# An inverse by exp(-ln) and a Newton step in place of a reciprocal, with new orders and banks, in a fused attention and expert layer

## The chip, the cores and the metric

The kernel runs on one core of a Trainium2 chip. The metric is the device time of one execution in microseconds, the median of several runs.

## What is computed

The input x has 8 sequences of 512 rows of 128. Each row is layer-normalised to xn, and the result is x + attention(xn) + experts(xn). Cut to what matters here:

```python
# attention: linear, with a running sum over the 512 rows of a sequence
q, k, v = split(rms_norm(xn) @ w_qkv.T)
q, k = rms_norm(q), rms_norm(k)
w = cumsum(exp(k)); kv = cumsum(exp(k) * v)
y = sigmoid(q) * kv / (w + 1e-6)
u, g = split(y @ w_swiglu.T)
attention = xn + (u * silu(g)) @ w_out.T
# experts: the two best of 8 for each row, 64 slots per expert in each sequence
probs = softmax(xn @ w_router)
dispatch = one_hot(slot of the row in its expert)       # sequence, row, expert, slot
h = gelu((dispatch^T xn) @ wi)                          # tanh form of gelu
experts = (probs * dispatch) @ (h @ wo)
```

In the kernel sigmoid(q) * kv / w is kv / (w * (1 + exp(-q))); this product w * (1 + exp(-q)) is `den`, its inverse `rden`.

## The kernel before

**Tiling.** Four rounds take two sequences each, g = 0 and 1, of four tiles of 128 rows, j = 0 to 3. The attention part needs cumulative sums along the rows, so exp(k), exp(k) * v and exp(-q) are turned by PE (`turn_w`, `turn_kv`, `turn_eq`: four f32 transposes into one PSUM bank each) and VectorE scans along the free dimension (`sum_w`, `sum_kv`). Precise products are made of f16 halves: hi * hi + lo * hi + hi * lo (`HALVES`).

**Stages.** The front of a pair a is: load x, `statistics` and `mean_var` (VectorE), `variance`, `deviation` (GpSimd), `normalise_x` (VectorE), `high_x`, `low_x` (GpSimd), a transposing DMA, `project` (eight, each three matmuls into a bank) and `route` (PE), `copy_qkv` (ScalarE), `mean_squares`, `rms` (GpSimd), `exp_qk` (ScalarE); and for the experts `copy_logits`, `choose_first`, `choose_second` (VectorE), `counts_before` (GpSimd), `positions` (PE), `count`, `slots`, `place` (VectorE), which end in the 0/1 matrix `D`. `softmax` (VectorE) and `halves_p` (GpSimd) make the gates' columns. The back of a pair b is: turns, `dispatch` (four, of the rows' halves with `D`), `gates`, `weigh_v` (exp(k) * v on GpSimd), the scans, `denominator`, `invert`, `mix`, `y_high`, `y_low` (VectorE), `swiglu` (PE), `tanh_gate` (ScalarE), `gate_v`, `gate_u` (VectorE), `attention_out` (PE), and for the experts `copy_ein` (ScalarE), `expert_up` (8), `gelu` (8), `expert_down` (4, two experts each), `eo_high`, `eo_low` (VectorE), then `combine` (PE) and `finish` (VectorE) and the store. A middle round does the back of b = a - 1 together with the front of a; there are three of them, a first round with a front only and a last one with a back only.

**What sets the order.** Each engine has one queue, written out by hand in `first_round`, `middle_round` and `last_round` of its block. Whatever waits holds up all that comes after it on its engine. The eight PSUM banks are given by tables (`PROJ_B`, `TW_B`, `HID_B` and so on); in front of each write to a bank PE waits for the last reader of what was there, so these waits follow from the tables and the orders.

**Lines that the change touches:** `statistics` (803), `denominator` (929), `invert` (938), `mix` (947), `round_wi` (1142), `add_x` (1195).

```python
803                     i = nc.vector.bn_stats(stats[:, t], xs[:, t])
...
929                 nc.vector.scalar_tensor_tensor(out=den[:], in0=bank[TQ_B[g]][:], scalar=1.0, in1=wsum[:],
930                                                op0=ALU.add, op1=ALU.mult).then_inc(den_ready[g], 1)
...
938                 nc.vector.reciprocal(rden[:], den[:]).then_inc(rden_ready[g], 1)
...
947                 nc.vector.tensor_tensor(y[:], kvsum[:], rden[:], ALU.mult).then_inc(y_ready[g], 1)
...
1142                nc.gpsimd.tensor_scalar(wi_hi[:, e], wi_sb[:, e], 0.0, 1.0, ALU.add, ALU.mult).then_inc(wi_hi_ready, 1)
...
1195                nc.gpsimd.tensor_tensor(res[:, n], xs[:], xn[:], ALU.add).then_inc(res_ready, 1)
```

The load of x for a pair waits until `normalise_x` and `add_x` of the pair before have read the buffer. SP's queue holds, in a middle round: both loads of x, both transposes of x, the store of g = 0, the transpose of `D` (which also waits for both parts of `combine`), the store of g = 1. ScalarE's tables are loaded where a function needs another set: gelu and tanh share one, exp has another.

## Time and profile before

| | |
|---|---|
| median of 3 runs | 178.64 us (177.67 to 178.65) |
| profiled execution, its time | 177.02 us |
| profiled execution, span from first to last instruction | 175.3 us |
| busy: PE, VectorE, ScalarE, GpSimd | 143.0, 148.3, 97.5, 88.3 us |
| mean granted clock of PE | 0.978 |

Times in the rows are from the span's start. Matmuls are pipelined: a group's start to the next group's start says what it costs, its own duration is longer by the pipe.

### The profile page before, as it was taken

How to read it: one execution, taken by the hardware profiler on the slowest of the kernel's cores; microseconds unless marked ns; L12 is line 12 of the kernel's file. 1: busy time of each engine (PE TensorE's matmuls, PEld its weight loads, DVE VectorE, ACT ScalarE, POOL GpSimd, SP SyncE). 2: the span in 40 equal slices, each digit the busy share in tenths (PEclk: the TensorE clock that was granted, in tenths of full speed). 3: DMA queues.
4: the chain of work that ended last, by engine and by line, in shares of the span. 5: the costliest groups of instructions: out<-in, count | busy, mean ns of one | idle time of the engine just before them, and what ended most of it. 6: DMA issues, size and time to landing. Idle time of an engine off the chain costs nothing.

```text
span 175.3 us, 4874 instructions
## 1 busy us (share of the span) xinstructions
PE 143.0 (82%) x1758; PEld 110.1 (63%) x1758; DVE 148.3 (85%) x324; ACT 97.5 (56%) x331; POOL 88.3 (50%) x134
## 2 busy tenths in 40 slices
PE   0303961998989999997889999996889999999991
PEld 0201321658857689686666696895656886888781
DVE  1583868899999999998999999999998899999541
ACT  2301887096425995974039995941287959642200
POOL 4389579980698348402892745208954393000000
PEclk9999996599999999999999999999999999999999
DMA  5876870922023002970060009910360039100003
GB/s 144 267 276 121 263 219 2 214 65 84 4 49 70 4 4 72 216 198 0 4 120 0 4 0 199 240 48 0 77 50 0 4 94 218 52 4 0 0 4 120
DMA packets 36471, 15.38 MB, mean 88 GB/s; under 512 B 25440, under 2 KB 34400, under 8 KB 36448
## 3 DMA queue, kind: packets, MB, share of 16 engines
q1 hardware_dynamic: 36448, 15.08, 36.4%
q8 instruction: 14, 0.23, 0.5%
q14 instruction: 9, 0.07, 0.1%
HBM read 6.69 MB, written 2.10 MB: 50 GB/s over the span
## 4 chain that ended last, share of the span: by engine, by line
POOL 34%; issue 34%; PE 14%; DVE 11%; ACT 2%; DMA 2%; POOLq 1%; DVEq 0%; SPq 0%; ACTq 0%
DVE xn L821 7%; POOL rqk L1207 7%; POOL kv L1213 6%; POOL res L1195 5%; POOL rstd L1154 4%; PE bank L492 3%; PE bank L513 3%; POOL rms_xn L1176 3%; PE bank L537 2%; DMA xs<-in_L_attn_x_dram 2%; POOL wi_hi L1142 2%; PE bank L422 1%; PE bank L528 1%; POOL before L1238 1%; PE bank L349 1%
## 5 line engine op out<-in xcount | busy, mean ns | idle before, releaser
L513 PE MATMUL bank<-wo_sb,hid 128*64 128x128 f32 x512 | 31.5, 275 | 6.2 <-DVE eo_lo L996 6.2
L513 PEld LDWEIGHTS bank<-wo_sb,hid 128*64 128x64 f32 x512 | 27.8, 137 | 9.0 <-ACT hid L701 4.5
L349 PE MATMUL bank<-w_in,xnT 128*128 128x384 f16 x96 | 22.9, 368 | 9.0 <-issue 7.9
L701 ACT ACTIVATE hid<-bank 128x512 f32<-128x512 f32 x32 | 18.8, 602 | 17.9 <-PE bank L492 17.4
L661 ACT ACTIVATE sq<-bank 128x128 f32<-128x128 f32 x64 | 17.3, 284 | 19.2 <-PE bank L349 18.9
L938 DVE RECIPROCAL rden<-den 128x512 f32<-128x512 f32 x8 | 26.7, 3337 | 0.0
L679 ACT ACTIVATE eqw<-qkv,rqk 128x128 f32<-128x128 f32 x64 | 19.6, 388 | 12.0 <-POOL rqk L1207 12.0
L492 PE MATMUL bank<-ein_hi,wi_hi 128*128 128x128 f16 x128 | 22.8, 220 | 1.2 <-ACT hid L701 1.0
L492 PE MATMUL bank<-ein_lo,wi_hi 128*128 128x128 f16 x128 | 22.7, 219 | 0.0
L492 PE MATMUL bank<-ein_hi,wi_lo 128*128 128x128 f16 x128 | 22.7, 219 | 0.0
L349 PEld LDWEIGHTS bank<-w_in,xnT 128*128 128x128 f16 x96 | 8.7, 104 | 18.5 <-issue 15.2
L1213 POOL TENSOR_TENSOR kv<-eqw,qkv 128x512 f32<-128x512 f32 x8 | 12.4, 1553 | 13.4 <-ACT eqw L679 13.4
L447 PE MATMUL bank<-D,xh 128*128 128x512 f16 x64 | 16.3, 397 | 0.0
L821 DVE TENSOR_SCALAR xn<-xs,mv,rstd 128x128 f32<-128x128 f32 x32 | 13.2, 483 | 2.6 <-POOL rstd L1154 2.3
L492 PEld LDWEIGHTS bank<-ein_hi,wi_hi 128*128 128x128 f16 x128 | 12.5, 98 | 3.8 <-issue 1.5
L537 PE MATMUL bank<-eo_hi,DT 128*128 128x128 f16 x128 | 14.7, 219 | 0.0
L537 PE MATMUL bank<-eo_lo,DT 128*128 128x128 f16 x128 | 14.7, 219 | 0.0
L1147 POOL TENSOR_SCALAR var_eps<-mv 128x8 f32<-128x8 f32 x4 | 0.8, 204 | 25.6 <-DVE mv L812 25.6
L661 ACT ACTIVATION_READ_ACCUMULATOR sq<-bank 128x1 f32 x64 | 13.6, 214 | 0.0
L1207 POOL TENSOR_TENSOR rqk<-msq,minus_half 128x8 f32<-128x8 f32 x8 | 13.2, 1650 | 0.6
L492 PEld LDWEIGHTS bank<-ein_hi,wi_lo 128*128 128x128 f16 x128 | 12.5, 98 | 0.7
L663 ACT ACTIVATE qkv<-bank 128x256 f32<-128x256 f32 x32 | 12.8, 398 | 0.0
(108 smaller groups left out, 342.9 us busy)
## 6 DMA issues: line engine op xcount, KB each, us to landing
xs<-in_L_attn_x_dram SPq DMA_DIRECT2D x8, 256.0 KB, 3.3
wi_sb<-in_L_ffn_wi_dram SPq DMA_DIRECT2D x1, 2048.0 KB, 10.0
out_dram<-out_sb SPq DMA_DIRECT2D x8, 256.0 KB, 2.3
wq_rows<-in_L_attn_w_qkv_dram SPq DMA_DIRECT2D x1, 192.0 KB, 3.4
ws_rows<-in_L_attn_w_swiglu_dram SPq DMA_DIRECT2D x1, 128.0 KB, 3.1
xnT<-xh SPq DMA_TRANSPOSE x8, 3.0
wo_rows<-in_L_attn_w_out_dram SPq DMA_DIRECT2D x1, 64.0 KB, 3.4
DT<-D SPq DMA_TRANSPOSE x4, 7.8
```

Of the source, the lines that this page charges most:

```text
L349: mm = pe.matmul(bank[PROJ_B[g][j]][:, 0:QKV], xnT[g][:, x_half, j * P:(j + 1) * P], w_in[:, w_half], start=(i == 0), stop=(i == 2))
L447: mm = pe.matmul(bank[EIN_B[g][m]][:], xh[:, g, m, j, :], D[:, g * J + j].rearrange("p e c -> p (e c)"), start=(j == 0), stop=(j == J - 1))
L492: mm = pe.matmul(bank[HID_B[e]][:, f], (wi_hi, wi_lo)[w_half][:, e, f], (ein_hi, ein_lo)[in_half][:, e].rearrange("p g c -> p (g c)"), sta ...
L513: mm = pe.matmul(bank[EO_B[ep]][a * C:(a + 1) * C, g * H:(g + 1) * H], hid[(2 * ep + a) % 4][:, k, g, :], wo_sb[:, 2 * ep + a, k, :], star ...
L537: mm = pe.matmul(bank[ACC_B[g]][:, j * P:(j + 1) * P], DT[:, g * J + j, ep, :], half[:, ep, g, :], start=False, stop=(ep == EP - 1 and i = ...
L661: nc.scalar.activation(sq[g][:, j, i], b[:, i * H:(i + 1) * H], ACT.Square, scale=float(H) ** -0.5, accum_out=ssq[g][:, j, i:i + 1])
L679: i = nc.scalar.activation(eqw[g][:, j, m], qkv[g][:, j, m * H:(m + 1) * H], ACT.Exp, scale=rqk[g][:, j, m:m + 1])
L701: nc.scalar.activation(hid[e % 4][:].rearrange("p k g c -> p (k g c)"), bank[HID_B[e]][:], ACT.Gelu_apprx_tanh).then_inc(hid_ready, 1)
L821: i = nc.vector.tensor_scalar(xn[:, t], xs[:, t], mv[:, t, 0:1], rstd[:, t:t + 1], ALU.subtract, ALU.mult)
L938: nc.vector.reciprocal(rden[:], den[:]).then_inc(rden_ready[g], 1)
L1207: nc.gpsimd.tensor_tensor(rqk[g][:].rearrange("p j n -> p (j n)"), msq[g][:].rearrange("p j n -> p (j n)"), minus_half[:], ALU.pow).then_i ...
L1213: nc.gpsimd.tensor_tensor(kv[g][:], eqw[g][:, :, 1], qkv[g][:, :, 2 * H:3 * H], ALU.mult).then_inc(kv_ready[g], 1)
```

## The change

VectorE's reciprocal (`invert`) goes. ScalarE computes `lden` = ln(den) and `rden` = exp(-lden) from one table set that has both; VectorE computes `nt` = den * rden and `ya` = kvsum * rden, and `y` = (nt - 2) * ya, one Newton step with its sign turned. To match, the two halves of the transposed w_swiglu are stored with scale -1. The kernel now places all table loads itself. `statistics` runs per sequence, each after its own load. The rounding of wi goes from GpSimd to ScalarE. GpSimd has one order for all rounds, with `add_x` behind `weigh_v` of g = 0. SP loads w_swiglu and w_out after wi. All banks and most places in the queues of PE, ScalarE and VectorE are new, and the waits on banks with them. The diff, cut to its core:

```diff
-        LOGITS_B, POS_B, GATE_B = 3, 3, 3
-        PROJ_B = ((0, 4, 0, 4), (0, 4, 0, 4))
-        TW_B, TKV_B, TQ_B = (1, 1), (2, 2), (0, 0)
-        U_B, V_B = (1, 1), (2, 2)
-        EIN_B = ((7, 4), (5, 6))
-        HID_B = (5, 6, 5, 6, 5, 6, 5, 6)
-        EO_B = (7, 7, 7, 7)
-        ACC_B = (5, 6)
+        LOGITS_B, POS_B, GATE_B = 4, 5, 0
+        PROJ_B = ((2, 6, 0, 3), (5, 6, 1, 6))
+        TW_B, TKV_B, TQ_B = (6, 5), (4, 3), (1, 6)
+        U_B, V_B = (7, 2), (2, 4)
+        EIN_B = ((0, 3), (7, 2))
+        HID_B = (7, 2, 4, 7, 1, 3, 3, 5)
+        EO_B = (5, 4, 1, 0)
+        ACC_B = (7, 4)
...
             def first_round():
                 load_x(0, 1)
                 load_x(0, 0)
-                load_w_gate()
                 load_w_in()
                 load_wi()
+                load_w_gate()
                 transpose_x(0, 0)
                 transpose_x(0, 1)
                 load_wo()
@@ -269,8 +275,8 @@
 
             def middle_round(a):
                 b = a - 1
+                load_x(a, 0)
                 load_x(a, 1)
-                load_x(a, 0)
                 transpose_x(a, 0)
...
                 elif e == 2:
+                    pe.wait_ge(kvsum_ready[0], n + 1)
+                elif e == 3:
                     pe.wait_ge(hid_ready, nth(n, E, 0))
-                elif e == 3:
-                    pe.wait_ge(hid_ready, nth(n, E, 1))
                 elif e == 4:
-                    pe.wait_ge(hid_ready, nth(n, E, 2))
+                    pe.wait_ge(den_ready[0], n + 1)
                 elif e == 5:
-                    pe.wait_ge(hid_ready, nth(n, E, 3))
+                    pe.wait_ge(kvsum_ready[1], n + 1)
                 elif e == 6:
-                    pe.wait_ge(hid_ready, nth(n, E, 4))
+                    pe.wait_ge(hid_ready, nth(n, E, 5))
                 elif e == 7:
-                    pe.wait_ge(hid_ready, nth(n, E, 5))
+                    pe.wait_ge(eo_lo_ready, nth(n, EP, 0))
...
             def middle_round(a):
                 b = a - 1
+                dispatch(b, 1, 0)
+                dispatch(b, 0, 0)
                 turn_w(b, 0)
                 turn_eq(b, 0)
-                dispatch(b, 1, 0)
+                dispatch(b, 1, 1)
                 turn_kv(b, 0)
-                dispatch(b, 1, 1)
-                dispatch(b, 0, 0)
+                turn_w(b, 1)
                 dispatch(b, 0, 1)
                 gates(b)
-                turn_w(b, 1)
+                turn_eq(b, 1)
+                expert_up(b, 0)
                 turn_kv(b, 1)
-                expert_up(b, 0)
                 expert_up(b, 1)
                 expert_up(b, 2)
+                expert_up(b, 3)
                 expert_down(b, 0)
-                expert_up(b, 3)
                 expert_up(b, 4)
-                turn_eq(b, 1)
+                expert_down(b, 1)
                 expert_up(b, 5)
-                expert_down(b, 1)
                 swiglu(b, 0)
                 expert_up(b, 6)
                 expert_down(b, 2)
+                expert_up(b, 7)
+                attention_out(b, 0)
                 project(a, 0, 0)
-                expert_up(b, 7)
                 project(a, 0, 1)
                 project(a, 0, 2)
                 route(a)
-                attention_out(b, 0)
-                project(a, 0, 3)
                 project(a, 1, 0)
                 swiglu(b, 1)
                 project(a, 1, 1)
+                project(a, 0, 3)
                 expert_down(b, 3)
                 project(a, 1, 2)
-                project(a, 1, 3)
                 positions(a)
                 attention_out(b, 1)
+                project(a, 1, 3)
                 combine(b, 0)
                 combine(b, 1)
 
...
+            def round_wi(e):
+                act.wait_ge(wi_in, 16)
+                nc.scalar.activation(wi_hi[:, e], wi_sb[:, e], ACT.Copy).then_inc(wi_hi_ready, 1)
...
+            def log_den(n, g):
+                act.wait_ge(den_ready[g], n + 1)
...
+                nc.scalar.activation(lden[:], den[:], ACT.Ln).then_inc(lden_ready[g], 1)
+
+            def inverse_den(n, g):
+                act.wait_ge(lden_ready[g], n + 1)
...
+                nc.scalar.activation(rden[:], lden[:], ACT.Exp, scale=-1.0).then_inc(rden_ready[g], 1)
...
             def first_round():
+                load_exp_ln()
                 copy_w_in()
+                round_wi(0)
+                round_wi(1)
+                round_wi(2)
+                round_wi(3)
                 copy_w_gate()
+                round_wi(4)
                 copy_qkv(0, 0, 0)
+                round_wi(5)
                 copy_qkv(0, 0, 1)
+                copy_qkv(0, 1, 0)
+                exp_logits(0)
                 copy_qkv(0, 0, 2)
-                exp_logits(0)
+                copy_qkv(0, 1, 1)
                 copy_qkv(0, 0, 3)
-                copy_qkv(0, 1, 0)
-                copy_qkv(0, 1, 1)
                 copy_qkv(0, 1, 2)
+                round_wi(6)
+                copy_qkv(0, 1, 3)
+                round_wi(7)
                 exp_qk(0, 0)
-                copy_qkv(0, 1, 3)
                 exp_qk(0, 1)
 
             def middle_round(a):
@@ -721,27 +774,35 @@
                 copy_ein(b, 1, 0)
                 copy_ein(b, 0, 0)
                 copy_ein(b, 1, 1)
+                log_den(b, 0)
                 copy_ein(b, 0, 1)
+                inverse_den(b, 0)
+                load_gelu_tanh()
                 gelu(b, 0)
                 gelu(b, 1)
                 gelu(b, 2)
                 gelu(b, 3)
+                load_exp_ln()
+                log_den(b, 1)
+                inverse_den(b, 1)
+                load_gelu_tanh()
                 gelu(b, 4)
                 gelu(b, 5)
                 tanh_gate(b, 0)
                 gelu(b, 6)
+                gelu(b, 7)
                 copy_qkv(a, 0, 0)
                 copy_qkv(a, 0, 1)
                 copy_qkv(a, 0, 2)
-                gelu(b, 7)
-                copy_qkv(a, 0, 3)
                 copy_qkv(a, 1, 0)
                 tanh_gate(b, 1)
                 copy_qkv(a, 1, 1)
+                copy_qkv(a, 0, 3)
+                load_exp_ln()
+                exp_logits(a)
+                copy_qkv(a, 1, 2)
+                copy_qkv(a, 1, 3)
                 exp_qk(a, 0)
-                copy_qkv(a, 1, 2)
-                exp_logits(a)
-                copy_qkv(a, 1, 3)
                 exp_qk(a, 1)
 
             def last_round():
@@ -749,13 +810,20 @@
                 copy_ein(3, 0, 0)
                 copy_ein(3, 1, 1)
                 copy_ein(3, 0, 1)
+                log_den(3, 0)
+                inverse_den(3, 0)
+                load_gelu_tanh()
                 gelu(3, 0)
                 gelu(3, 1)
                 gelu(3, 2)
                 gelu(3, 3)
-                tanh_gate(3, 0)
+                load_exp_ln()
+                log_den(3, 1)
+                inverse_den(3, 1)
+                load_gelu_tanh()
...
+            def den_by_inverse(n, g):
+                dve.wait_ge(rden_ready[g], n + 1)
...
+                nc.vector.tensor_tensor(nt[:], den[:], rden[:], ALU.mult).then_inc(nt_ready[g], 1)
+
+            def first_mix(n, g):
+                dve.wait_ge(rden_ready[g], n + 1)
+                dve.wait_ge(kvsum_ready[g], n + 1)
...
-                nc.vector.reciprocal(rden[:], den[:]).then_inc(rden_ready[g], 1)
+                nc.vector.tensor_tensor(ya[:], kvsum[:], rden[:], ALU.mult).then_inc(ya_ready[g], 1)
 
             def mix(n, g):
-                dve.wait_ge(rden_ready[g], n + 1)
-                dve.wait_ge(kvsum_ready[g], n + 1)
+                dve.wait_ge(nt_ready[g], n + 1)
+                dve.wait_ge(ya_ready[g], n + 1)
...
-                nc.vector.tensor_tensor(y[:], kvsum[:], rden[:], ALU.mult).then_inc(y_ready[g], 1)
+                nc.vector.scalar_tensor_tensor(out=y[:], in0=nt[:], scalar=-2.0, in1=ya[:],
+                                               op0=ALU.add, op1=ALU.mult).then_inc(y_ready[g], 1)
...
@@ -1034,34 +1112,37 @@
                 sum_w(b, 0)
                 denominator(b, 0)
                 sum_kv(b, 0)
-                invert(b, 0)
+                sum_w(b, 1)
                 copy_gates(b)
+                den_by_inverse(b, 0)
+                first_mix(b, 0)
+                denominator(b, 1)
                 mix(b, 0)
+                statistics(a, 0)
                 y_high(b, 0)
-                sum_w(b, 1)
+                statistics(a, 1)
+                mean_var(a)
+                sum_kv(b, 1)
                 y_low(b, 0)
-                statistics(a)
-                mean_var(a)
                 eo_high(b, 0)
-                sum_kv(b, 1)
-                eo_low(b, 0)
                 normalise_x(a, 0)
                 normalise_x(a, 1)
+                gate_v(b, 0)
+                eo_low(b, 0)
                 eo_high(b, 1)
-                denominator(b, 1)
+                gate_u(b, 0)
+                eo_high(b, 2)
+                first_mix(b, 1)
+                den_by_inverse(b, 1)
                 eo_low(b, 1)
-                gate_v(b, 0)
-                invert(b, 1)
-                eo_high(b, 2)
-                gate_u(b, 0)
                 mix(b, 1)
                 y_high(b, 1)
+                y_low(b, 1)
                 copy_logits(a)
-                y_low(b, 1)
                 choose_first(a)
-                eo_low(b, 2)
                 choose_second(a)
                 gate_v(b, 1)
+                eo_low(b, 2)
                 gate_u(b, 1)
                 eo_high(b, 3)
                 eo_low(b, 3)
...
-            def middle_round(a):
+            def first_round(a):
                 variance(a)
                 deviation(a)
                 square_of_xn(a)
@@ -1283,19 +1335,18 @@
                 high_x(a, 1)
                 low_x(a, 1)
                 rms_of_xn(a)
-                add_x(a)
+                counts_before(a)
                 mean_squares(a, 0)
                 rms(a, 0)
-                counts_before(a)
-                weigh_v(a, 0)
                 mean_squares(a, 1)
                 rms(a, 1)
                 halves_p(a)
+                weigh_v(a, 0)
+                add_x(a)
                 weigh_v(a, 1)
 
-            first_round()
-            for a in range(1, PAIRS):
-                middle_round(a)
+            for a in range(0, PAIRS):
+                first_round(a)
```

## Rows read from the trace of the kernel before

**Rows 1.** Page, parts 1 and 2: engines' busy time; granted clock in 40 slices.

```profile
PE 143.0 (82%) x1758; PEld 110.1 (63%) x1758; DVE 148.3 (85%) x324; ACT 97.5 (56%) x331; POOL 88.3 (50%) x134
...
PEclk9999996599999999999999999999999999999999
```

**Rows 2.** PE, PEld, VectorE, ScalarE, GpSimd busy (and counts): a round, the last stretch.

```profile
71.00:107.50 36.50, 33.29 (x438) 26.71 (x437) 34.30 (x78) 23.55 (x82) 19.27 (x28) 1.00 0.32 71
...
148.80:172.50 23.70, 22.75 (x324) 19.68 (x324) 18.52 (x31) 7.10 (x11) 0.00 (x0) 1.00 0.08 24
```

**Rows 3.** Groups by line and shape, VectorE: busy us, mean ns, idle before.

```profile
L938 DVE RECIPROCAL rden<-den 128x512 f32<-128x512 f32 x8 | 26.7, 3337 | 0.0
...
L947 DVE TENSOR_TENSOR y<-kvsum,rden 128x512 f32<-128x512 f32 x8 | 5.5, 683 | 0.1
```

**Rows 4.** Timeline of PE, one round: start us, us, instructions, idle before.

```profile
68.42 0.61 PE L373 MATMUL bank<-ident,eqw 128*128 128x128 f32 x4
...
70.16 0.60 PE L389 MATMUL bank<-ident,kv 128*128 128x128 f32 x4
70.59 2.75 PE L447 MATMUL bank<-D,xh 128*128 128x512 f16 x12
73.19 0.94 PE L460 MATMUL bank<-pcols,D 128*128 128x4 f16 x32
73.99 0.63 PE L373 MATMUL bank<-ident,eqw 128*128 128x128 f32 x4
...
83.92 1.97 PE L513 MATMUL bank<-wo_sb,hid 128*64 128x128 f32 x32 [1.94 <-DVE eo_lo L996]
...
90.66 0.66 PE L349 MATMUL bank<-w_in,xnT 128*128 128x384 f16 x3
...
91.83 0.65 PE L349 MATMUL bank<-w_in,xnT 128*128 128x384 f16 x3
...
93.15 0.74 PE L319 MATMUL bank<-w_router,xnT 128*128 128x8 f16 x24
93.75 1.14 PE L528 MATMUL bank<-w_back,s 128*128 128x128 f32 x8
94.73 1.14 PE L349 MATMUL bank<-w_in,xnT 128*128 128x384 f16 x6
95.70 1.46 PE L422 MATMUL bank<-y,w_gate 128*128 128x512 f16 x6
97.00 0.65 PE L349 MATMUL bank<-w_in,xnT 128*128 128x384 f16 x3
...
105.25 0.50 PE L373 MATMUL bank<-ident,eqw 128*128 128x128 f32 x3
```

**Rows 5.** Timeline of SP's queue, between two rounds.

```profile
68.67 4.83 SPq L252 DMA_TRANSPOSE DT<-D  x1
...
74.22 1.14 SPq L225 DMA_DIRECT2D xs<-in_L_attn_x_dram  x2
```

**Rows 6.** Timeline of VectorE: two rows of the start, two of a round.

```profile
27.16 2.28 DVE L897 TENSOR_TENSOR D<-prio,slot 128x4096 f16<-128x4096 f16 x1
...
31.45 1.75 DVE L796 TENSOR_TENSOR wi_lo<-wi_sb,wi_hi 128x512 f16<-128x512 f32 x1 [0.79 <-POOL wi_hi L1142]
...
79.52 1.64 DVE L803 BATCH_NORM_STATS2 stats<-xs 128x6 f32<-128x128 f32 x8 [0.67 <-DMA xs<-in_L_attn_x_dram]
...
83.89 3.28 DVE L821 TENSOR_SCALAR xn<-xs,mv,rstd 128x128 f32<-128x128 f32 x8
```

**Rows 7.** Timeline of ScalarE: last exponentials of the start, first table switch.

```profile
35.01 2.45 ACT L679 ACTIVATE eqw<-qkv,rqk 128x128 f32<-128x128 f32 x8 [4.01 <-POOL rqk L1207]
...
39.40 1.28 ACT L701 ACT_TABLE_LOAD   x1
40.70 1.08 ACT L701 ACTIVATE hid<-bank 128x512 f32<-128x512 f32 x2
```

**Rows 8.** Timeline of GpSimd: one product beside VectorE's work.

```profile
66.17 2.01 POOL L1213 TENSOR_TENSOR kv<-eqw,qkv 128x512 f32<-128x512 f32 x1 [2.45 <-ACT eqw L679]
```

More of the change, by code:

```diff
@@ L104, in layer @@
         den = sb("den", [P, T])
+        lden = sb("lden", [P, T])
+        nt = sb("nt", [P, T])
+        ya = sb("ya", [P, T])
         rden = sb("rden", [P, T])
@@ L617, in last_round @@
                 expert_up(3, 5)
-                turn_kv(3, 1)
+                swiglu(3, 0)
                 expert_up(3, 6)
                 expert_down(3, 2)
-                attention_out(3, 0)
                 expert_up(3, 7)
@@ L624, in last_round @@
                 expert_down(3, 3)
+                attention_out(3, 0)
                 attention_out(3, 1)
@@ L1009, in first_round @@
             def first_round():
-                statistics(0)
+                statistics(0, 1)
+                statistics(0, 0)
                 mean_var(0)
+                rest_w_in()
                 normalise_x(0, 0)
                 normalise_x(0, 1)
-                rest_w_in()
                 rest_wi(0)
+                rest_wi(1)
+                rest_wi(2)
                 rest_w_gate()
-                rest_wi(1)
+                rest_wi(3)
+                rest_wi(4)
                 copy_logits(0)
```

241 lines of the change are left out of this document (120 added, 121 removed).

## The prediction

> **What bounds the kernel now.** I began with parts 1 and 2 of the page: VectorE is busy 148.3 us and PE 143.0 us of a span of 175.3 us, and the granted clock is full nearly everywhere [rows 1]. Neither share tells which of them rules, so I cut the span at the ends of combine. The three inner rounds are alike; one runs from 68.42 to 105.25, 36.83 us [rows 4]. In such a stretch VectorE works 34.30 of 36.50 us and PE 33.29 [rows 2]. The timelines then tell who waits: PE stands 1.94 us before one expert_down because VectorE has not written eo_lo [rows 4], while VectorE's longest idle time in a round is 0.67 us, for x [rows 6]. So VectorE's queue sets the round, with PE only some 10% behind it. In the last 23.70 us PE works 22.75 and is the bound itself [rows 2]. At the start the chain is mixed: VectorE finishes D at 29.44 [rows 6], but the second group's exponentials stand 4.01 us for GpSimd and end at 37.46 [rows 7].
>
> The profiled execution took 177.02 us, 1.6 us less than the median of 178.64. I make the sum against 177.02 and add 1.6 at the end.
>
> **The mix, on VectorE and ScalarE.** A reciprocal takes 3.34 us and goes, twice a round. The product nt = den * rden and the product ya = kvsum * rden come in its place; both have the shape and operands of the old y, 0.68 us [rows 3]. The Newton step itself replaces the old y one for one. VectorE saves 2 x (3.34 - 2 x 0.68) = 3.95 us a round and needs 34.3 - 3.95 = 30.4 us. The other end of an added product is 1.75 us, what such a tensor_tensor with two SBUF inputs took beside GpSimd [rows 6]; I take 0.68, since in the new order GpSimd's products should be over when nt and ya run, some 7 us into the round. Rows 8 show the other side: GpSimd's kv took 2.01 us while VectorE built D. The Trainium skill ("SBUF — State Buffer", SBUF: two separate sides) calls this an exclusive lock between GpSimd and a VectorE operation with two SBUF inputs, which would speak against two more such products; the trace agrees that the two stretch each other. By that rule at its worst four products a round would cost 4 x 1.07 = 4.3 us more and VectorE would save nothing, which comes to rival (b).
>
> ScalarE gets a logarithm and an exponential per group, about 0.60 us each (the gelu of that size takes 1.08 for two) and two more table switches a round of 1.28 [rows 7]: 23.55 [rows 2] + 2.4 + 2.6 = 28.5 us a round, so it is no bound. What matters is its order. The first pair stands before gelu 0, between copies of the dispatched rows. Its switch to the gelu table is not new there, and copy_ein covers the wait for den. The second pair stands with two switches between gelu 3 and gelu 4: 2 x 1.28 + 2 x 0.60 = 3.8 us, with gelu 4 and everything behind it queued. PE has meanwhile expert_down 0, up 4, down 1, up 5, swiglu 0: by rows 4 (down 1.97 at most, up 0.68, swiglu 1.30) 6.6 us. Up 6 then waits for gelu 5, which follows gelu 3 by 3.8 + 1.2 = 5.0 us, or 5.7 from the end of up 3. It is covered, with 0.9 us to spare. The rows fix the switch: it starts at 39.40, lasts 1.28, and the gelu starts at 40.70 [rows 7]. The Trainium skill ("ScalarE: Activation LUTs", What ACT_TABLE_LOAD costs) puts 1283 ns on the load and about 1380 ns on a drain with it; the trace shows the load alone, but by the page the two added switches would eat that cover (a rival below).
>
> **Orders and banks, on PE.** No matmul is added. PE's round, by starts in rows 4: four dispatches at 0.87, gates 0.80, six turns at 0.43, eight ups at 0.68 (91.83 - 90.66 less a project of 0.49), four downs at 1.9, two swiglu at 1.30, eight projects at 0.49, route 0.60, two attention_out at 0.98, combine 3.6 (what remains of 97.00 to 105.25): 32.7 us. Of this 20.3 us now stand before project(a,0,0), as up 7 and attention_out 0 move ahead of it, and 12.4 us after it. The many new banks take away waits of PE on the bank's last reader; the remaining ones I followed one by one and found two that bind. Up 7 waits for eo_lo 0, which VectorE does after the eight normalisations and gate_v: about 0.9 us. attention_out 0 waits for s 0, some 0.3 us. Both end before the next item does, so they cost nothing beyond it.
>
> **What is late next.** It is x. The load of the next pair stands on SP's queue behind the transposing of D (4.83 us of issue) and the second store: it starts 74.22 - 68.42 = 5.8 us after combine [rows 4, 5], and x was there at 79.52, 11.1 us after combine [rows 6]. Now statistics are taken per sequence in the order of the loads, so when the second half lands only half of the 1.64 us is left. Before, from the first statistics to the first normalisation 4.37 us passed [rows 6]; now 4.4 - 0.8 = 3.6, at 14.7 to 15.0 us of the round in place of 15.5. From the first normalisation to the first project it was 90.66 - 83.89 = 6.8 us (halves on GpSimd, the transpose, SP's queue). So project(a,0,0) starts at 21.8 us, not at PE's 20.3. GpSimd's add_x moves behind weigh_v 0; the load waits for it, and it should end at 5 us, before SP gets there. Then 12.4 us of work follow, with 0.9 us of waits: route for the second transpose 0.6, swiglu 1 for the logits 0.2, attention_out 1 and positions near 0.1. Choosing, GpSimd's counts, positions, D fit into the stretch as they do now. **Round: 21.8 + 13.3 = 35.1, 1.7 us less**, for two full rounds 3.4. From below, PE alone: 32.7. From above, the old 36.8.
>
> **The start.** Eight roundings of wi (7 us) leave GpSimd for ScalarE, where I cost them at 0.6 each, 4.8 us; four run in ScalarE's idle time before the first projection, four between the copies. GpSimd is then free when the choice is made, and VectorE has nothing beside it: the counts lose about 1.2 us that VectorE's products cost them, positions and D follow, and with a later product of VectorE's gone from before D it ends at about 27.8 in place of 29.44. The second group's rms no longer stands behind two roundings, weigh_v and halves on GpSimd; exponentials end at about 32.6 in place of 37.46. In an ordinary round they end 2.5 us after combine (project(a,1,3) ends 3.6 us before that end; four copies 1.1, two exponentials 2 x 2.45), so round 0 behaves as if begun at 30.1. Its x comes earlier (no store on SP's queue), which gives 0.6: end of combine at 30.1 + 35.1 - 0.6 = 64.6 in place of 68.42, **3.8 us less**. The weights' loads are the doubt: w_swiglu and w_out now come behind the 2 MB of wi, the first projections' banks wait for their copies, and ScalarE does four roundings first. Between wi landing at 12.9 and 14.5 that costs 0 to 1.3 us. The clock falls to half around 26 to 35 us now [rows 1]; I assume it for the first two dispatches again. Copying w_gate with scale -1, the new first loads on SP and rest_w_in ahead of the normalisation lie in idle time.
>
> **The end.** The last round is PE's work in both kernels; its wait for s 1 gets attention_out 0 as cover. Of the 0.95 us of idle time in rows 2 I take **0.9 us**.
>
> **Sum.** 3.8 + 3.4 + 0.9 = 8.1. The walk has every hand-over at its shortest; I give back 0.4 us a round, 1.3 in all: 6.8. 177.0 - 6.8 = 170.2, and on the scale of the median 171.8 us. Its own range is 169.5 to 174.
>
> **The rivals.** (a) PE alone rules: x lands early enough that project starts at 20.3 and nothing waits after; a round of 33.5, 1.6 less than above, three times: 167. Against it: x's landing hangs on SP's queue, which no edit shortens. 0.13.
> (b) The chain from x rules so wholly that rounds stay at 36.8: the change does not do what it says to the rounds, because the reciprocal was covered or because four products at 1.75 us eat its 3.95. Then half of the start (2 us of the 3.8, the rest is the shorter round) and 0.9 remain: 175.7. For it: x's wait of 0.67 us already stands in the trace. Against it: the waits of PE on eo_lo. 0.20.
> (c) A table switch costs twice its row: the two before gelu 4 add 2.56, less 0.65 to 0.9 of cover, some 1.8 us in each of four rounds, 7.2: 179, no change. With the drain of "ScalarE: Activation LUTs" in the Trainium skill, 1.38 each, it would be about 179.7. The row at 40.70 speaks against it. 0.05.
> (d) Slower: a loop over rounds by way of GpSimd. All four exponential groups now stand behind the last copies, weigh_v 0 behind them, add_x behind that, the load of x behind add_x. If GpSimd's operations run at their long ends (2.01 [rows 8]) and add_x ends after SP is ready, each microsecond goes into x, the projections, the copies and the exponentials again. It decides from add_x ending 5.8 us after combine; slower than now from 2.3 us beyond that a round; at 3.5 beyond, three rounds: 171.8 + 10.5 = 182. 0.12.
> The forecast has 0.50. Faster by over 1%, which is about what a measurement of this kernel can tell from no change, is the forecast, (a) and nearly all of (b), 0.81; within 1% is (c) and a rest, 0.07; slower 0.12. The range takes in (a), the forecast and (b) with the bounds of the start, 166 to 177.
>
> **What would show it.** After: no RECIPROCAL of 128x512; VectorE near 31 us a round; 16 table loads of 1.28; combine's ends 35 us apart, the first at 64 to 66; PE idle just before project(a,0,0) and not before expert_down. I am wrong if PE waits before up 6 (c), if x waits on add_x (d), or if the first combine ends after 67.

## The result, and the profile after

The changed kernel takes 167.23 us in its first series (median of four runs, 164.88, 166.40, 168.06 and 168.92; before 178.28). In a second series, beside the experiments, it takes 165.98 us (6 runs, 164.94 to 167.24; before 177.79), ratio 0.934 [0.930, 0.939]. Ratios, here and below, leave out runs of a slower state, over 1.5% above the quickest of their kernel; of the first four this leaves 164.88 and 166.40, ratio 0.929 [0.920, 0.939]. The forecast was 171.8: the direction was right, but the forecast's own range began at 169.5, so the kernel is quicker than it allowed. On the scale of the spans the gain is 11.7 us where the sum had 6.8. The wide range (166 to 177) held the first median and just missed the second. The profile of the first series is of its run of 168.06 us, so the rows below are those of the second series (execution 165.33 us, span 163.6) and of the first only where it is said.

Page of the changed kernel, first profile, parts 1 and 2, which answer to [rows 1]; under it groups by line and shape of VectorE and ScalarE (busy us, mean ns, idle before), which answer to [rows 3]:

```profile
PE 140.0 (84%) x1758; PEld 109.4 (66%) x1758; DVE 130.4 (78%) x332; ACT 121.3 (73%) x363; POOL 78.0 (47%) x126
...
PEclk9999998799999999999999999999999999999999
```
```profile
L1005 DVE TENSOR_TENSOR nt<-den,rden 128x512 f32<-128x512 f32 x8 | 5.5, 683 | 0.1
L1014 DVE TENSOR_TENSOR ya<-kvsum,rden 128x512 f32<-128x512 f32 x8 | 5.5, 683 | 0.1
...
L713 ACT ACTIVATE lden<-den 128x512 f32<-128x512 f32 x8 | 5.0, 630 | 0.3
L725 ACT ACTIVATE rden<-lden 128x512 f32<-128x512 f32 x8 | 5.0, 628 | 0.2
```

VectorE lost 17.9 us over four rounds, ScalarE gained 23.8, PE has the same 1758 matmuls. The bound has moved: PE is now the busiest engine. Changed kernel, second series, stretches (PE, PEld, VectorE, ScalarE, GpSimd busy, clock, DMA), a round and the last 23.7 us, which answer to [rows 2]:

```profile
61.80:96.70 34.90, 33.66 (x443) 26.78 (x440) 30.83 (x79) 29.03 (x89) 18.96 (x29) 1.00 0.35 77
...
137.10:160.80 23.70, 22.99 (x331) 20.16 (x329) 17.66 (x34) 11.73 (x17) 0.45 (x1) 1.00 0.12 31
```

PE works 33.66 of 34.90 us, VectorE 30.83, ScalarE 29.03. Timeline of PE, same run (start, us, instructions, idle before), which answers to [rows 4]:

```profile
26.44 3.02 PE L454 MATMUL bank<-D,xh 128*128 128x512 f16 x8 [2.53 <-DVE D L964]
...
61.81 1.89 PE L454 MATMUL bank<-D,xh 128*128 128x512 f16 x8
...
81.51 0.23 PE L499 MATMUL bank<-ein_hi,wi_hi 128*128 128x128 f16 x1 [0.68 <-DVE eo_lo L1073]
82.53 1.13 PE L539 MATMUL bank<-w_back,s 128*128 128x128 f32 x8 [0.17 <-DVE s L1047]
83.49 1.63 PE L367 MATMUL bank<-w_in,xnT 128*128 128x384 f16 x9
85.51 0.74 PE L328 MATMUL bank<-w_router,xnT 128*128 128x8 f16 x24 [0.39 <-issue]
...
96.70 0.59 PE L454 MATMUL bank<-D,xh 128*128 128x512 f16 x2
...
118.91 1.64 PE L367 MATMUL bank<-w_in,xnT 128*128 128x384 f16 x9 [1.39 <-DMA xnT<-xh]
131.57 1.89 PE L454 MATMUL bank<-D,xh 128*128 128x512 f16 x8
```

A dispatch now opens a round, so the round boundaries are 61.81, 96.70 and 131.57: rounds of 34.89 and 34.87. The wait of 1.94 us before an expert_down [rows 4] is gone; in the first of these rounds PE waits 0.68 us on eo_lo before up 7, 0.17 on s and 0.39 before route, in the second 1.39 us on a transpose of x. Timelines of VectorE and SP's queue, same run, which answer to [rows 6] and [rows 5]:

```profile
3.84 1.66 DVE L870 BATCH_NORM_STATS2 stats<-xs 128x6 f32<-128x128 f32 x8 [2.38 <-issue]
...
24.09 2.29 DVE L964 TENSOR_TENSOR D<-prio,slot 128x4096 f16<-128x4096 f16 x1
...
72.31 0.87 DVE L870 BATCH_NORM_STATS2 stats<-xs 128x6 f32<-128x128 f32 x4 [0.98 <-DMA xs<-in_L_attn_x_dram]
...
77.03 3.31 DVE L888 TENSOR_SCALAR xn<-xs,mv,rstd 128x128 f32<-128x128 f32 x8
```
```profile
62.06 4.83 SPq L258 DMA_TRANSPOSE DT<-D  x1
...
67.60 1.09 SPq L231 DMA_DIRECT2D xs<-in_L_attn_x_dram  x2
```

ScalarE, same run, which answers to [rows 7]: the last exponentials of the start, then the two added switches with their pair.

```profile
26.09 4.92 ACT L703 ACTIVATE eqw<-qkv,rqk 128x128 f32<-128x128 f32 x16
...
69.70 2.51 ACT L745 ACTIVATE hid<-bank 128x512 f32<-128x512 f32 x4
72.22 1.28 ACT L650 ACT_TABLE_LOAD   x1
73.52 0.63 ACT L713 ACTIVATE lden<-den 128x512 f32<-128x512 f32 x1
74.18 0.63 ACT L725 ACTIVATE rden<-lden 128x512 f32<-128x512 f32 x1
74.83 1.28 ACT L654 ACT_TABLE_LOAD   x1
```

**Where the time came from.** Span 175.3 to 163.6, 11.7 us less: the first dispatch after combine at 61.81 in place of 68.42 is 6.6; two rounds, 69.76 in place of 74.03 (105.25 - 68.42 = 36.83 [rows 4], the next 37.20), are 4.3; the last stretch, 32.0 in place of 32.85, is 0.8. The next round before ends here:

```profile
142.45 0.61 PE L373 MATMUL bank<-ident,eqw 128*128 128x128 f32 x4
```

### The profile page after: what moved, and what is told of

It is laid out like the page before. It is cut to its first block, busy times and chain, and to the rows that moved or that the text cites. A ratio compares the mean times of both kernels' runs of the same rounds, so it can differ in the third digit from the quotient of the medians.

```text
span 166.3 us, 4931 instructions
## 1 busy us (share of the span) xinstructions
PE 140.0 (84%) x1758; PEld 109.4 (66%) x1758; DVE 130.4 (78%) x332; ACT 121.3 (73%) x363; POOL 78.0 (47%) x126
## 4 chain that ended last, share of the span: by engine, by line
PE 45%; issue 18%; POOL 15%; DVE 9%; DMA 9%; SPq 1%; POOLq 0%; ACT 0%; DVEq 0%
PE bank L524 9%; PE bank L367 7%; PE bank L499 7%; DMA wi_sb<-in_L_ffn_wi_dram 6%; PE bank L454 5%; PE bank L548 4%; POOL rqk L1286 4%; PE bank L433 3%; POOL kv L1292 3%; PE bank L539 3%; DMA xnT<-xh 2%; POOL rstd L1233 2%; PE bank L328 2%; DVE D L964 1%; PE bank L388 1%
## 5 line engine op out<-in xcount | busy, mean ns | idle before, releaser
L685 ACT ACTIVATE sq<-bank 128x128 f32<-128x128 f32 x64 | 18.6, 326 | 4.8 <-PE bank L367 4.8
L367 PE MATMUL bank<-w_in,xnT 128*128 128x384 f16 x96 | 20.9, 353 | 1.0 <-DMA xnT<-xh 0.5
L454 PE MATMUL bank<-D,xh 128*128 128x512 f16 x64 | 16.9, 402 | 2.5 <-DVE D L964 2.5
L685 ACT ACTIVATION_READ_ACCUMULATOR sq<-bank 128x1 f32 x64 | 15.7, 259 | 0.0
L548 PE MATMUL bank<-eo_hi,DT 128*128 128x128 f16 x128 | 14.7, 219 | 0.0
L548 PE MATMUL bank<-eo_lo,DT 128*128 128x128 f16 x128 | 14.7, 219 | 0.0
L977 DVE TENSOR_TENSOR_SCAN wsum<-ones,bank 128x512 f32<-128x512 f32 x8 | 9.7, 1210 | 6.1 <-PE bank L388 6.1
L687 ACT ACTIVATE qkv<-bank 128x256 f32<-128x256 f32 x32 | 14.2, 443 | 0.0
L688 ACT ACTIVATE qkv<-bank,rms_xn 128x128 f32<-128x128 f32 x32 | 14.0, 439 | 0.0
L1303 POOL TENSOR_SCALAR before<-chosen 128x32 f16<-128x32 f16 x4 | 0.9, 216 | 25.2 <-DVE chosen L919 25.2
```

What stands on the lines that cost most here:

```text
L367: mm = pe.matmul(bank[PROJ_B[g][j]][:, 0:QKV], xnT[g][:, x_half, j * P:(j + 1) * P], w_in[:, w_half], start=(i == 0), stop=(i == 2))
L454: mm = pe.matmul(bank[EIN_B[g][m]][:], xh[:, g, m, j, :], D[:, g * J + j].rearrange("p e c -> p (e c)"), start=(j == 0), stop=(j == J - 1))
L548: mm = pe.matmul(bank[ACC_B[g]][:, j * P:(j + 1) * P], DT[:, g * J + j, ep, :], half[:, ep, g, :], start=False, stop=(ep == EP - 1 and i = ...
L685: nc.scalar.activation(sq[g][:, j, i], b[:, i * H:(i + 1) * H], ACT.Square, scale=float(H) ** -0.5, accum_out=ssq[g][:, j, i:i + 1])
L687: nc.scalar.activation(qkv[g][:, j, 0:2 * H], b[:, 0:2 * H], ACT.Copy)
L688: nc.scalar.activation(qkv[g][:, j, 2 * H:], b[:, 2 * H:QKV], ACT.Copy, scale=rms_xn[:, t:t + 1]).then_inc(qkv_read[g], 1)
```

## The experiments

Times are medians; each ratio is to the kernel before on the same chip (177.6 to 178.1 us).

**The changed kernel again** (no edit). It asks whether the forecast failed at the start or in the rounds.

> The changed kernel once more, unchanged, for its scatter. Its runs so far lie 4 us apart (164.88 to 168.92), those of before 1 us. Theory (the landing of x): the four runs differ in the landing of x and of its transposes, so a profile of a quicker run shows the same start (first combine ending near 64 us) and shorter rounds, 34 us in place of 35.1. Rival (the start): the quicker run's first combine ends 2 to 3 us earlier and its rounds are 35 us as well.

Measured 165.98 us. Both terms were too small, the start by more: 6.6 against 3.8, the rounds 4.3 against 3.4. The rival's numbers held: against the first profile (first combine at 64.02, rounds of 35.38 and 34.88) the first combine ends 2.2 us earlier, and the rounds are 35 us in both. So the start's gain is 4.4 us in the one profile and 6.6 in the other.

**x earlier.** A second buffer of x; the load of the next pair stands right behind the transposes of this one, not behind D's.

```diff
-        xs = sb("xs", [P, GJ, H])
+        xs = [sb(f"xs{i}", [P, GJ, H]) for i in range(2)]
...
                 transpose_x(a, 1)
+                if a + 1 < PAIRS:
+                    load_x(a + 1, 0)
+                    load_x(a + 1, 1)
```

> x gets two buffers, and SP issues the loads of the next pair right behind the transposes of x, ahead of the stores and of the transposing of D. Theory (x is what is late in a round): PE loses its waits for x's transposes, rounds fall to 33.0 to 33.8 us, the time to 162 to 164 us and the scatter to about 1 us. Rival (VectorE's queue is late whenever x comes: kvsum, eo_lo): the rounds stay at 35 us and the time within 1% of the changed kernel.

Measured 165.33 us, 0.928 [0.925, 0.932]: not to be told from the changed kernel. VectorE's queue and PE, with the same columns:

```profile
72.69 0.87 DVE L873 BATCH_NORM_STATS2 stats<-xs 128x6 f32<-128x128 f32 x4
...
77.40 3.31 DVE L891 TENSOR_SCALAR xn<-xs,mv,rstd 128x128 f32<-128x128 f32 x8
...
85.93 0.74 PE L331 MATMUL bank<-w_router,xnT 128*128 128x8 f16 x24 [0.44 <-issue]
```

x's wait is gone, but the statistics still start 9.4 us after combine (63.25), because VectorE gets to them no sooner. The profile does show something: the first round takes 33.86 us, without the wait on eo_lo. But the second takes 34.82, as PE still waits 1.37 us for the transposes, and round 0 is longer, with PE's clock at its lower level from 26.35 to about 32 us. So the load alone takes about 1 us out of one round, and the median does not show it.

**Statistics at the head of the round**, with the two buffers:

```diff
                 b = a - 1
+                statistics(a, 0)
+                statistics(a, 1)
+                mean_var(a)
                 sum_w(b, 0)
...
                 mix(b, 0)
-                statistics(a, 0)
                 y_high(b, 0)
-                statistics(a, 1)
-                mean_var(a)
```

> x in two buffers and loaded ahead, as before, and VectorE does the statistics and mean_var of the next pair at the head of a round, where it now idles some 1.5 us for the first turn. Theory (PE waits for x's transposes because VectorE's queue starts the normalisation late, not because x lands late): normalisation starts some 2 us earlier in a round, PE's waits for route and project go, rounds of 33.3 to 33.8 us, 162 to 163.5 us, and the runs lie closer together. Rival (the transposes' own landing makes the waits): no change, 165 to 166 us with the same scatter.

Measured 162.02 us (161.59 to 162.36), 0.912 [0.909, 0.916], the best version here. Its round (columns as in the stretches above) and VectorE's two rows:

```profile
61.50:94.90 33.40, 33.32 (x443) 26.82 (x441) 30.68 (x79) 28.66 (x89) 19.19 (x29) 1.00 0.36 80
```
```profile
62.32 1.64 DVE L873 BATCH_NORM_STATS2 stats<-xs 128x6 f32<-128x128 f32 x8
...
74.11 3.28 DVE L891 TENSOR_SCALAR xn<-xs,mv,rstd 128x128 f32<-128x128 f32 x8
```

The normalisation starts 12.6 us into the round in place of 15.2, PE works 33.32 of 33.40 us, and the waits on eo_lo (which stands behind the normalisation on VectorE) and on the transpose are gone together. Transposes that happened to land early do not explain it: with the same order, but the roundings on GpSimd (further below), two of them land 3.4 and 4.5 us after their issue in the second round, and PE waits for neither; both rounds take 33.36 us.

**The same place with one buffer**, the load again behind D's transpose:

> The changed kernel with statistics and mean_var at the head of VectorE's middle round, as in e8_stats_first, but with the one buffer of x and its load behind the transpose of D on SP's queue. Theory: x's load is the limit of where statistics can stand; it starts 5.8 us and lands some 8 to 11 us after the end of combine, so VectorE stands idle that long at the head of its queue, the scans, den and the mix come as much later, PE waits for y and kvsum, and the round grows from 34.9 to 39 or more: 176 to 190 us, ratio 0.99 to 1.06. So the earlier x alone (e2_x_ahead: 165.3) and the earlier statistics alone bring nothing, and both together bring the 4 us. Rival: the place in the queue is all, x's load is early enough in this order: 161.5 to 164 us, ratio 0.91 to 0.92.

Measured 191.91 us, 1.082 [1.078, 1.086], a little above the theory's end. VectorE and PE, then a round:

```profile
79.22 0.87 DVE L870 BATCH_NORM_STATS2 stats<-xs 128x6 f32<-128x128 f32 x4 [7.94 <-DMA xs<-in_L_attn_x_dram]
...
83.20 1.09 PE L410 MATMUL bank<-ident,eqw 128*128 128x128 f32 x4 [6.66 <-DVE wsum L977]
```
```profile
70.40:114.00 43.60, 36.09 (x441) 29.09 (x439) 30.95 (x79) 28.67 (x88) 18.54 (x29) 0.88 0.28 62
```

The load and the place are one chain with two links: the load alone brings next to nothing in the median (0.65 us), the place alone costs 26 us, both bring 4. The theory left out the last row's clock: PE stands 6.66 us, its granted clock falls to half, its mean in the round is 0.88, and its work takes 36.09 us in place of 33.3.

**The mix alone**: the kernel before with the new mix, in the old orders and banks. The second pair of ln and exp had to go where the old order has den ready, after gelu 6.

```diff
+                log_den(b, 0)
                 copy_ein(b, 0, 1)
+                inverse_den(b, 0)
+                load_gelu_tanh()
...
                 gelu(b, 6)
+                load_exp_ln()
+                log_den(b, 1)
+                inverse_den(b, 1)
+                load_gelu_tanh()
```

> The kernel before with the new mix alone: exp(-ln) on ScalarE at the like places, the Newton step, the two negated weights, tables loaded by hand; old orders, old banks, reciprocals gone. Theory (VectorE's work is the bound before): VectorE saves 3.95 us a round, and with PE's old waits on one bank some of it stays, 171 to 175 us. Rival (only the new orders make room): 177 to 179 us, no change.

Measured 186.00 us, 1.046 [1.042, 1.050]: slower, which neither side expected. Waits of PE in this kernel (total, times, longest):

```profile
PE bank L518 <- DVE eo_lo L1056: 6.8, 6, 1.5
...
PE bank L354 <- ACT qkv L678: 4.3, 4, 1.3
PE bank L497 <- ACT hid L735: 4.0, 4, 1.1
```

PE's waits on ScalarE (qkv, hid) are 0.9 and 1.0 us before; here they are 4.3 and 4.0, and the wait on eo_lo is as long as ever (6.2 before). Together these two waits are 6.4 us longer, most of the 8. What VectorE saves shows in none of PE's waits there, and what ScalarE gets does. The products also show the upper end of their bound: the second group's nt took 1.88 us in the rounds, beside GpSimd's add_x, a little above the 1.75, against 0.68 in the changed order.

**The orders alone**: the changed kernel with the reciprocal back and without ln, exp, Newton's step and their switches. One place differs: in the last round the second scan of exp(k) * v stands behind the first mix. At its place in the changed kernel, with the one buffer, it would wait for a mix that stands behind it in the same queue, so that version gave no time.

```diff
-                nc.vector.tensor_tensor(nt[:], den[:], rden[:], ALU.mult).then_inc(nt_ready[g], 1)
+                nc.vector.reciprocal(rden[:], den[:]).then_inc(rden_ready[g], 1)
...
-                nc.vector.scalar_tensor_tensor(out=y[:], in0=nt[:], scalar=-2.0, in1=ya[:], ...
+                nc.vector.scalar_tensor_tensor(out=y[:], in0=kvsum[:], scalar=-1.0, in1=rden[:], ...
```

> The changed kernel with the reciprocal back on VectorE, without ln, exp, the Newton step and the two added table switches of each round; orders and banks as changed, but the last round's second scan of exp(k) * v behind the first mix, as it must be with one buffer. Theory (the mix pays for the rounds): VectorE needs 34.3 us a round again, rounds of 36 us or more, the first combine as in the changed kernel near 62 to 64 us: 171 to 175 us. Rival (new orders and banks pay): within 1% of the changed kernel's 166 us.

Measured 179.96 us (177.25 to 182.06), 1.003 [0.999, 1.008]: no gain. A round of an execution of 180.11 us:

```profile
66.80:104.30 37.50, 33.83 (x442) 26.81 (x440) 34.53 (x77) 24.40 (x83) 19.03 (x29) 1.00 0.32 71
```

The first combine ends at 66.82 and the next two rounds take 37.5 us each, so up to 141.79 us this profile is 0.7 us ahead of before (142.45) and 10.2 behind the changed kernel (131.57). The rest is lost in the last stretch, 36.6 us in place of 32.85, where the displaced scan stands. So the mix alone costs 8 us, the orders alone 2 or nothing, and the two together bring 12: the saved VectorE time counts only in an order that puts ScalarE's new work where PE has something else to do.

**More switches, first try**: each of the two added loads written twice in a row.

> The changed kernel with each of the two table switches between gelu 3 and gelu 4 issued twice, 2.57 us more of ScalarE's time at that place in each of four rounds. Theory (PE's work covers the switches, with 0.5 to 0.9 us to spare): PE waits for gelu 5 ahead of up 6, 1.7 to 2.0 us a round, of which the waits for x's transposes that follow hide part in three rounds: 4 to 8 us slower, 170 to 174 us. Rival (ScalarE's queue has slack there): under 1% slower.

Measured 166.65 us, 0.937 [0.933, 0.942]. ScalarE at that place:

```profile
74.52 1.28 ACT L650 ACT_TABLE_LOAD   x1
...
77.12 1.28 ACT L654 ACT_TABLE_LOAD   x1
```

Each pair shows as one load, so nothing was added and the run says nothing on the cover.

**More switches, with other sets in between**, on the kernel with the statistics first:

```diff
                 load_exp_ln()
+                load_gelu_tanh()
+                load_exp_ln()
                 log_den(b, 1)
```

> The kernel of e8_stats_first with two more real table switches between gelu 3 and gelu 4 of every back (exp set, gelu set, exp set, then ln, exp, gelu set), so that ScalarE gets 2.57 us more in one place of each of four rounds and nothing else changes. Theory, the cover of the prediction: PE reaches up 6 about 0.5 us after gelu 5 has ended, so the cover is 0.5 to 0.9 us; gelu 5 becomes PE's wait in front of up 6, PE loses 1.7 to 2.1 us a round, and the time is 168 to 170 us against 162.0, ratio about 0.95. Rival: ScalarE works 29 of 33.4 us a round, so 4 us a round are free and the switches cost nothing that can be measured: 161.5 to 163.5 us, ratio 0.91 to 0.92. Second rival: a switch between sets costs more than its row; then PE waits for more than 2.6 us a round and the time is above 172.

Measured 169.51 us, 0.954 [0.950, 0.958], 7.5 more. ScalarE, then PE before up 6:

```profile
75.84 1.28 ACT L657 ACT_TABLE_LOAD   x1
77.13 1.28 ACT L653 ACT_TABLE_LOAD   x1
78.42 0.63 ACT L716 ACTIVATE lden<-den 128x512 f32<-128x512 f32 x1
...
82.17 0.23 PE L502 MATMUL bank<-ein_hi,wi_hi 128*128 128x128 f16 x1 [1.62 <-ACT hid L748]
```

PE waits 1.62 to 1.71 us in each of four rounds: of 2.57 us added, 2.57 - 1.62 = 0.95 was free. That is the cover of the prediction (0.9); the price is near rival (c)'s, 1.62 to 1.71 us a round against 1.8, and the 4.7 us a round in which ScalarE is idle gave no more than the 0.95. The four waits are 6.6 of the 7.5 us. The rest goes with the clock of the start: four turns of round 0 start at 35.01 in place of 34.16 though the first dispatch starts at 26.47 in both, as PE works at the lower level to about 31.6 us here and to 30.7 there.

**The roundings on GpSimd**, in the changed kernel:

```diff
-                nc.scalar.activation(wi_hi[:, e], wi_sb[:, e], ACT.Copy).then_inc(wi_hi_ready, 1)
+                nc.gpsimd.tensor_scalar(wi_hi[:, e], wi_sb[:, e], 0.0, 1.0, ALU.add, ALU.mult).then_inc(wi_hi_ready, 1)
```

> The changed kernel with the eight roundings of wi back on GpSimd (one ahead of the rms of xn, five ahead of the counts, two behind the first rms), none on ScalarE. It prices the start. Theory (the start was worth more than the 3.8 us forecast since GpSimd was in its way in several places): D ends 1 to 1.5 us later, the first combine 1.5 to 2.5 us later, the time 167.5 to 168.5 us. Rival (ScalarE's roundings cost as much as GpSimd's): within 1%, 165 to 167 us.

Measured 169.33 us, 0.955 [0.950, 0.960]. That is 3.35 us more, above what either side expected. The rounds stay at 34.9; the first combine ends at 65.96, 4.2 us later. But the run doesn't price the roundings alone, as PE's row shows:

```profile
19.52 1.12 PE L367 MATMUL bank<-w_in,xnT 128*128 128x384 f16 x3 [3.06 <-DVE w_gate L847]
```

In the new order VectorE's lower halves of wi stand ahead of the copies of w_gate, so a late rounding holds up project: a wait that the kernel before doesn't have.

**The roundings on GpSimd without that wait**: on the kernel with the statistics first, VectorE's lower halves of wi behind w_gate and the choice.

> The kernel of e8_stats_first with the roundings of wi on GpSimd as before, and VectorE's lower halves of wi behind the copies of w_gate and the choice, so that nothing of PE waits for a rounding as project did in e7_round_pool (3.06 us for w_gate). Theory: the roundings' own worth is what the start's rows show between choice and D, some 1.2 to 1.8 us for counts beside VectorE's products, and the later second exponentials; D starts 1 to 2 us later than 24.1 and the first combine ends 1.5 to 2.5 us later: 163.5 to 164.6 us, ratio 0.92 to 0.927. Rival: the roundings are worth as much as e7_round_pool showed, because GpSimd itself is late: the first combine ends 3.5 to 4.2 us later, 165.5 to 166.2 us, ratio 0.932 to 0.936. Second rival: nothing hangs on them in the start: 162.0 us.

Measured 164.36 us, 0.925 [0.922, 0.928], 2.3 more. VectorE, ScalarE and GpSimd:

```profile
21.17 2.59 DVE L855 TENSOR_TENSOR wi_lo<-wi_sb,wi_hi 128x512 f16<-128x512 f32 x4
25.73 2.29 DVE L955 TENSOR_TENSOR D<-prio,slot 128x4096 f16<-128x4096 f16 x1
...
31.80 2.45 ACT L702 ACTIVATE eqw<-qkv,rqk 128x128 f32<-128x128 f32 x8 [2.75 <-POOL rqk L1281]
...
22.02 1.21 POOL L1301 TENSOR_TENSOR before<-before,chosen 128x32 f16<-128x32 f16 x2
23.30 0.55 POOL L1305 TENSOR_TENSOR total<-before,chosen 128x16 f16<-128x16 f16 x1
```

D starts 1.6 us later (25.73 against 24.12), and the first combine ends at 63.91, 2.4 us later. That is the theory's 1.5 to 2.5, not the 4.2 of the run before. Of the 1.6, 1.3 are the counts, which now run beside VectorE's products, and 0.25 the choice beside the roundings. The remaining 0.8 is PE's clock: after the first dispatch PE works at the lower level from 28.08 to about 33.1 us here, and from about 27.3 to 30.7 without the edit. The second exponentials wait 2.75 us for GpSimd, but that costs nothing: from its first dispatch to the first combine PE waits for nothing. The same counts took 0.57 and 0.22 us with VectorE idle. The Trainium skill ("SBUF — State Buffer", SBUF: two separate sides) says that a GpSimd operation and a VectorE one with two SBUF inputs lock each other out; these rows agree, 1.21 against 0.57 us.

**The first statistics in the old order** (g = 0 first, whose half of x comes last), on the kernel with the statistics first:

```diff
-                statistics(0, 1)
                 statistics(0, 0)
+                statistics(0, 1)
                 mean_var(0)
```

> The kernel of e8_stats_first with the two statistics of the first round in the order of the kernel before: g = 0 first, whose half of x is loaded last. Theory: a term of the start that the prediction left out; in the changed kernel the first statistics start at 3.84 us and the first normalisation at 8.42, before at 4.67 and 9.24, so half of the statistics hides behind the second load. Undone, the first normalisation, D and the first combine come 0.8 us later and the rounds stay at 33.4: 162.8 us, ratio 0.917, first combine at 62.3 in place of 61.5. Rival: the start is set by the landing of wi and the roundings, not by the normalisation; D and the first combine stay within 0.3 us and the time at 162.0.

Measured 163.88 us (162.49 to 164.62), 0.922 [0.918, 0.926]. In the profile D starts at 24.81 in place of 24.12 and the first combine ends at 62.21 in place of 61.51, 0.7 us, rounds unchanged; the term that the theory named is there. The medians differ by 1.9, with more scatter in this kernel; the profile explains only the 0.7. Part of the scatter goes with the mean granted clock: the two quickest runs (162.49, 162.71) have 0.987 and 0.989, three of the other four 0.979.

## Why the prediction was right in direction and wrong in size

**The term that failed is the start, and in it the path.** The prediction has "3.8 us less"; it was 6.6 in the profile of the second series and 4.4 in that of the first. The 3.8 was made of 1.5 for the moment from which round 0 behaves like any other (31.6 to 30.1, counted from the second group's exponentials), 1.7 for the shorter round and 0.6 for x. PE's rows at the start of round 0 say otherwise, before and (above) after:

```profile
30.04 1.12 PE L373 MATMUL bank<-ident,eqw 128*128 128x128 f32 x4 [3.55 <-ACT eqw L679]
```

Before, PE's round 0 opened with turns and waited for the first group's exponentials. In the new order it opens with a dispatch, and PE waits 2.53 us for D; from then on it waits for no exponentials, although the second group's end only at 31.0 us (forecast 32.6), and where they come 2.75 us late they hold up nothing either. So round 0 begins with D, at 26.44 in place of 30.04, 3.6 us earlier. Another 0.6 us is the clock, which the prediction took to be as before: PE works at the lower of its two levels from 30.04 to 34.6 before and from 27.1 to 30.5 after, 4.6 and 3.4 us. These 4.2 us stand where the forecast had 1.5; all else in round 0 is 2.4 where the forecast had 1.7 + 0.6.

D itself was forecast to end at 27.8 and ends at 26.4. The rows of VectorE, the last step of the choice and the first use of the counts, before and after:

```profile
22.08 0.23 DVE L852 TENSOR_TENSOR chosen<-cand,top_rank 128x64 f16<-128x64 f32 x1
26.02 0.29 DVE L879 SCALAR_TENSOR_TENSOR counted<-bank,chosen 128x128 f32<-128x128 f32 x1 [1.01 <-PE bank L360]
```
```profile
20.73 0.23 DVE L919 TENSOR_TENSOR chosen<-cand,top_rank 128x64 f16<-128x64 f32 x1
23.44 0.29 DVE L946 SCALAR_TENSOR_TENSOR counted<-bank,chosen 128x128 f32<-128x128 f32 x1 [2.49 <-PE bank L378]
```

From the choice to the counts it is 3.71 us before and 2.48 now, 1.2 less, as forecast; the product that went from before D is 0.5, as forecast. Left out of the sum was that the choice itself ends 1.35 us earlier. Of this, 0.8 is the first statistics, which stand in the order of the loads and start at 3.84 in place of 4.67 (the run with the old order puts 0.7 on it). The other 0.54 is the choice's own time, 3.14 us in place of 3.68; that GpSimd's roundings no longer run beside it is the likely reason, and the run with the roundings back on GpSimd shows 0.25 of it.

**The rest of the 5.8 us** between 171.8 and 165.98: rounds 0.9, the 0.4 a round that I gave back for hand-overs and that never came due 1.3, and the step from the profiled execution to the median, forecast 1.6, measured 0.65 in this series, 0.9. With the 2.8 of the start less 0.1 at the end that is 5.8. Some 0.4 of the rounds' 0.9 comes from before: its second full round took 37.20 us, and the forecast went by 36.83. The sum of PE's terms, 32.7, comes to 32.6 when added; with the statistics first PE's work measures 33.3.

**The mix** held: VectorE's round is 30.83 us (forecast 30.4), ScalarE's 29.03 (28.5), both products take 0.68, all 16 table loads 1.28, and the second group's nt, which ran beside GpSimd in the mix alone, was near the upper bound, 1.88 against 1.75.

**The cover** of the switches held at 0.95 us. The trace also decides between row and page: the loads at 75.84 and 77.13 and the ln at 78.42 follow each other at 1.29 us, so the drain of about 1380 ns that the Trainium skill ("ScalarE: Activation LUTs", What ACT_TABLE_LOAD costs) adds to a switch is not there.

**What is late next** was half right. The forecast round was 35.1 and project(a,0,0) at 21.8 us in it; measured are 34.9 and 83.49 - 61.81 = 21.7, and 13.2 us follow (forecast 13.3). But "it is x" was too short. x's load moved one round by 1 us by itself; VectorE's place for the statistics moved both, once x was there, and then PE's idle time before project vanished with its wait on eo_lo, which I had costed as covered. In the first full round the late normalisation (15.2 us into the round, forecast 14.7 to 15.0) holds up eo_lo and the transposes. In the second x is in time and the normalisation starts at 14.2 us, but the transposes land 3.4 and 4.7 us after their issue, and PE waits 1.39 us for them. Statistics at the head of the round (normalisation at 12.6 us) give cover against both.

**The rivals.** (a), PE alone at 167 us, lies near the measured times by accident: its mark, a round of 33.5, came only with the statistics first (33.4), at 162.0. (b) fell: rounds are not 36.8. (c) fell by the row; its price, 1.8 us a round, was near the 1.62 to 1.71 that two more switches cost. (d) did not come about: the load of x starts 67.60 - 61.81 = 5.8 us after combine, straight behind the store, so add_x, which ends 4.5 us after combine, never held it.

**What stays open.** The two profiles of the same kernel have their first combine at 64.02 and 61.81. Their rows tell where this arises: 0.7 us are there at the first dispatch (27.14 and 26.44), as w_swiglu and w_out land later and PE turns them at 14.35 and 12.99; 1.5 arise in round 0, where a transpose of x lands 4.5 us after its issue in the one and 3.0 in the other, so that route waits 1.81 and 0.33 us. Why a transpose lands after 3.0 us once and after 4.7 another time, no run shows. The share of the clock at the start is read from rows, without an experiment of its own. What the displaced scan costs the run with the reciprocal back is not separated.

## What to carry to other kernels

An engine's saved time counts only where the order lets the next engine use it: price the edit and the order together, since each alone can lose. When the late thing is a chain of a load and a place in a queue, move both, and find the second link by asking what the waiting engine does until the data is there. At a start, ask which chain the first waiting engine follows in the new order (here D, not the exponentials), and follow the first transfers in the order of their issue; sums over steady rounds miss what hides there.

## What the runs showed of the hardware

A load of ScalarE's table set written twice in a row shows once in the trace (74.52, 77.12), while loads of other sets in between all show and cost 1.28 us each. Around a stand of PE of 6.66 us the granted clock falls to half; the mean of the round is 0.88, and four f32 transposes take 1.09 us in place of 0.60 [rows 4], as at the lower of its two levels, 1.2 of 2.4 GHz; PE's work in that round is 36.09 - 33.32 = 2.8 us longer. At the start PE works 3.4 to 5.0 us at that level, depending on the version, which moves the first combine by some 0.8 us. A VectorE product of two f32 tiles of 128x512 takes 0.68 us alone and 1.88 beside a GpSimd sum; two of GpSimd's small count operations take 0.57 us alone and 1.21 beside VectorE's products. A transposing DMA of x between SBUF tiles lands 3.0 to 4.7 us after its issue.
